# Delta attention in one fused kernel: mixing matrices transposed in SBUF by VectorE instead of placed through DRAM, gram rows ordered by chunk, first value projections moved

## The edit

The solved matrices are no longer stored to DRAM and loaded into `bd`: one `dve.transpose` of 32x32 blocks turns `m_bh` (partition = sequence and head) into `mixing` (partition = token of one of four sequences), 1,024 elements on each partition. For this the rows of the solve are ordered by chunk of sequences: the fold writes four matmuls of 256 columns in place of two of 512, each store and each load of grams is cut in four by chunk (two of the last loads are issued by ACT), and beta is loaded in four parts. The mixing matmuls have values of 32 rows x 128 columns as the loaded operand and 32 moving columns, in place of 64x64 and 64; there are 16 for a pair of heads as before. Their results go to four PSUM banks instead of two. Values 2 and 3 get other banks, value 1 and value 2 are projected earlier, and the convolution of value 0 stands ahead of the last decayed products on VectorE. The clearing of `bd` is gone, there are 14 warm-up matmuls for 26, and the output matmuls rotate over three banks.

```diff
-    WARM = 26
+    WARM = 14
...
-    bd = m.sb("bd", [P, H * NT, P])
+    mixing = m.sb("mixing", [P, 4 * K8, T])
...
-    FINAL = ((T // 2, T), (T // 4, T // 2), (0, T // 4))
+    FINAL = ((T // 2, T), (4, T // 2), (0, 4))
...
-        return (PROJ, PROJ + 1, GRAM, GRAM + 1, PROJ, PROJ + 1, PROJ, PROJ + 1)[k]
+        return (PROJ, PROJ + 1, ABC, GRAM, PROJ, PROJ + 1, PROJ, PROJ + 1)[k]
...
-        return (PROJ, PROJ + 1, GRAM, GRAM + 1)[q]
+        return (PROJ, PROJ + 1, GRAM)[(4 * k + q) % 3]
...
+        dve.wait_ge(s_mix, len(FINAL))
+        dve.transpose(mixing[:, :, :].rearrange("p n t -> p t n"),
+                      m_bh.rearrange("p s t -> p t s")).then_inc(s_mixing, 1)
...
-    def place_mixing(eng, i, groups):
-
-        first, end = FINAL[i]
-        for b4 in groups:
-            eng.dma_start(bd[T * b4 + first:T * b4 + end, :, T * b4:T * b4 + T],
-                          m_dram[b4:P:GB, first:end, :].rearrange("n s t -> s n t")).then_inc(s_bd, 16)
+    def store_grams(eng, e):
+
+        for b4 in range(GB):
+            first = T * b4 + 8 * e
+            eng.dma_start(g_dram[first:first + 8, :, :].rearrange("n s c -> s n c"),
+                          g_sb[T * b4:T * b4 + T, e % 2, :, :]).then_inc(s_gw[e], 16)
+
+    def load_grams(eng, e, chunks):
+
+        eng.wait_ge(s_gw[e], 16 * GB)
+        for b4 in chunks:
+            first = T * b4 + 8 * e
+            eng.dma_start(a_bh[first:first + 8, :, :, :].rearrange("n s a t -> n (s a t)"),
+                          g_dram[first:first + 8, :, :].rearrange("n s c -> n (s c)")).then_inc(s_ar, 16)
...
-            def load_grams(e):
-                sp.wait_ge(s_gw[e], 16 * 4)
-                sp.dma_start(a_bh[ROWS * e:ROWS * e + ROWS, :, :, :].rearrange("p s a t -> p (s a t)"),
-                             g_dram[ROWS * e:ROWS * e + ROWS, :, :].rearrange("r s c -> r (s c)")).then_inc(s_ar, 16)
-
             for e in range(LOADS):
                 sp.wait_ge(s_gev, e + 1)
-                for j in range(4):
-                    r = ROWS * e + B * j
-                    sp.dma_start(g_dram[r:r + B, :, :].rearrange("b s c -> s b c"),
-                                 g_sb[32 * j:32 * j + 32, e % 2, :].rearrange("s (b c) -> s b c", c=2 * T)).then_inc(s_gw[e], 16)
-                load_grams(e)
-            sp.wait_ge(s_cleared, 1)
-            for i, (first, end) in enumerate(FINAL):
-                sp.wait_ge(s_mix, i + 1)
-                sp.dma_start(m_dram[:, first:end, :].rearrange("r s t -> r (s t)"),
-                             m_bh[:, first:end, :].rearrange("r s t -> r (s t)")).then_inc(s_mw[i], 16)
-                sp.wait_ge(s_mw[i], 16)
-                place_mixing(sp, i, range(GB if i < len(FINAL) - 1 else 2))
+                store_grams(sp, e)
+                load_grams(sp, e, range(GB if e < LOADS - 1 else 2))
...
-            pool.memset(bd[:, :, :], 0.0).then_inc(s_cleared, 1)
...
             def sum_halves(k):
-                for o8 in range(2):
-                    pe.wait_ge(s_half, 4 * k + 2 * o8 + 2)
-                    if k % 2 == 0 and o8 == 0:
-                        wait(pe, s_gev, k // 2)
-                    j = 2 * (k % 2) + o8
-                    pe.matmul(banks[32 * j:32 * j + 32, GSUM, :], fold,
-                              pairs[:, k % 2, 2 * o8:2 * o8 + 2, :].rearrange("p q c -> p (q c)"),
-                              start=True, stop=True).then_inc(s_gsum, 1)
+                pe.wait_ge(s_half, 4 * k + 4)
+                if k % 2 == 0:
+                    wait(pe, s_gev, k // 2)
+                for b4 in range(GB):
+                    mm = pe.matmul(banks[T * b4:T * b4 + T, GSUM, N * (k % 2):N * (k % 2) + N], fold,
+                                   pairs[:, k % 2, :, 2 * T * b4:2 * T * b4 + 2 * T], start=True, stop=True)
+                mm.then_inc(s_gsum, 1)
 
             def value(k):
                 if k == 0:
                     pe.wait_ge(s_wvg[0], 16)
                 if k < 2:
                     pe.wait_ge(s_tap, tapped(K8 - 1, k))
-                elif k < 4:
-                    pe.wait_ge(s_prod, 4 * K8 - 1)
+                elif k == 2:
+                    pe.wait_ge(s_E, 2 * K8)
+                elif k == 3:
                     pe.wait_ge(s_iq, 1)
...
+                    if k == K8 - 1:
+                        value(2)
...
                 if s == LAG_PV - 1:
                     value(0)
+                if s == LAG_PV:
+                    value(1)
                 for k in now(LAG_PV):
-                    if k:
+                    if k > 2:
                         value(k)
...
                         for _ in range(WARM):
                             pe.matmul(banks[:, OUT, :], identb[:, :],
                                       diag[:, 0:BB // 2, :].rearrange("p b t -> p (b t)").bitcast(BF16), start=True, stop=True)
-                        pe.wait_ge(s_bd, 16 * GB * len(FINAL))
+                        pe.wait_ge(s_gev, LOADS)
+                        pe.wait_ge(s_mixing, 1)
                     pe.wait_ge(s_v, k + 1)
-                    pe.wait_ge(s_sg, 2)
+                    pe.wait_ge(s_sg, 2 * K8)
                     wait(pe, s_raw, k)
                     for t in range(4):
-                        for h in range(2):
-                            for r in range(2):
-                                half = slice(64 * r, 64 * r + 64)
-                                mm = pe.matmul(banks[64 * h:64 * h + 64, OUT + r, 64 * t:64 * t + 64],
-                                               v_sb[half, k, t, 64 * h:64 * h + 64], bd[half, 4 * k + t, half],
-                                               start=True, stop=True)
+                        for b4 in range(GB):
+                            rows = slice(T * b4, T * b4 + T)
+                            mm = pe.matmul(banks[:, MIXED + b4, T * t:T * t + T], v_sb[rows, k, t, :],
+                                           mixing[rows, 4 * k + t, :], start=True, stop=True)
                     mm.then_inc(s_o, 1)
...
+                if s == LAG_SILUV + 2:
+                    load_grams(act, LOADS - 1, range(2, GB))
...
-                if s == OUT_STEP:
-                    act.wait_ge(s_mw[-1], 16)
-                    place_mixing(act, len(FINAL) - 1, range(2, GB))
                 for k in past(LAG_O):
                     act.wait_ge(s_o, k + 1)
                     wait(act, s_y, 4 * (k - 3) if k > 3 else 0)
-                    act.copy(zT[:, k % 4, :].rearrange("p (t r c) -> p r t c", r=2, c=64),
-                             banks[:, OUT:OUT + 2, 0:N].rearrange("p r (t c) -> p r t c", c=64)).then_inc(s_raw, 1)
+                    act.copy(zT[:, k % 4, :].rearrange("p (t r c) -> p r t c", r=GB, c=T),
+                             banks[:, MIXED:MIXED + GB, 0:P].rearrange("p r (t c) -> p r t c", c=T)).then_inc(s_raw, 1)
...
+                for k in now(LAG_V):
+                    if k == 0:
+                        convolve_values(k)
...
-                for k in now(LAG_V):
-                    if k == 0:
-                        convolve_values(k)
```

More of the change, by code:

```diff
@@ L866, in delta_attention @@
     LOADS = 4
-    ROWS = P // LOADS
     SCALE = float(DH) ** -0.5
@@ L873, in delta_attention @@
     g_dram = nc.dram_tensor("gram", (P, T, 2 * T), F32, kind="Internal").ap()
-    m_dram = nc.dram_tensor("mixing", (P, T, T), F32, kind="Internal").ap()
     banks = m.ps("banks", [P, 8, 512])
     PROJ, ABC, GRAM, GSUM, OUT, YS = 0, 2, 3, 5, 6, 7
+    SSZ, MIXED = ABC, GRAM + 1
     SSQ = 256
@@ L939, in delta_attention @@
     s_gw = [m.sem(f"gw{i}") for i in range(LOADS)]
-    s_mw = [m.sem(f"mw{i}") for i in range(3)]
     s_adram = [m.sem(f"adram{i}") for i in range(3)]
-    s_cleared = m.sem("cleared")
-    s_solve, s_mix, s_root, s_bd = (m.sem(n) for n in ("solve", "mix", "root", "bd"))
+    s_solve, s_mix, s_root, s_mixing = (m.sem(n) for n in ("solve", "mix", "root", "mixing"))
     s_pv, s_pg, s_tap3v, s_tapv, s_vs, s_vT, s_v, s_sg = (
@@ L1002, in add_halves @@
     def add_halves(pool, k, q):
-        wait(pool, s_gsum, 2 * (k - 1) if k > 1 else 0)
+        wait(pool, s_gsum, k - 1 if k > 1 else 0)
         pool.wait_ge(s_prod, 4 * k + q + 1)
@@ L1028, in solve @@
     def solve(dve):
-        dve.wait_ge(s_ar, 16 * LOADS)
+        dve.wait_ge(s_ar, 16 * LOADS * GB)
         flat = a_bh[:, :, :, :].rearrange("p s a t -> p (s a t)")
@@ L1083, in _ @@
             sp.wait_ge(s_made, BT)
-            sp.dma_start(beta[:, :], bt[:, :]).then_inc(s_beta, 16)
+            for b4 in range(GB):
+                sp.dma_start(beta[T * b4:T * b4 + T, :],
+                             bt[:, :].rearrange("h (i j t) -> h i j t", i=2, j=GB)[:, :, b4, :]).then_inc(s_beta, 16)
             for part in range(3):
@@ L1276, in transpose_values @@
                 if k == 0:
-                    pe.wait_ge(s_E, 2 * K8)
+                    pe.wait_ge(s_prod, 4 * K8)
                 else:
@@ L1280, in transpose_values @@
```

(20 more changed lines are left out.)

2 lines of the change are left out of this document (1 added, 1 removed).

## What the kernel has to compute

```python
def _L0_attn_ref(hidden_states, Wq, Wk, Wv, conv_q, conv_k, conv_v, Wf1, Wf2, Wb, A_log, dt_bias, Wg, bg, norm_w, Wo):
    q = _short_conv(hidden_states @ Wq, conv_q).reshape(B, T, H, DK)   # likewise k, v
    q = _l2norm(q) * SCALE
    k = _l2norm(k)
    g_eff = -jnp.exp(A_log)[:, None] * jax.nn.softplus(g_grouped + dt_bias.reshape(H, NG))
    beta = jax.nn.sigmoid(hidden_states @ Wb)
    def step(S, inp):
        qt, kt, vt, gt, bt = inp
        S = S * jnp.exp(gt)[..., None]
        err = jnp.einsum('bhk,bhkv->bhv', kt, S)
        delta = bt[..., None] * (vt - err)
        S = S + kt[..., None] * delta[:, :, None, :]
        ot = jnp.einsum('bhk,bhkv->bhv', qt, S)
        return (S, ot)
    _, o = jax.lax.scan(step, S0, (tm(q), tm(k), tm(v), tm(g_eff), tm(beta)))
    gate = (hidden_states @ Wg + bg).reshape(B, T, H, DV)
    y = o * jax.nn.silu(gate)
    y = y * jax.lax.rsqrt(jnp.mean(y * y, -1, keepdims=True) + EPS) * norm_w
    return y.reshape(B, T, H * DV) @ Wo
```

## The kernel as it stood

| what | value |
|---|---|
| time, median of 3 runs | 378.85 us (376.27 to 381.57) |
| time of the profiled execution | 378.86 us, span 377.1 us on core 2, its slowest |
| spans of the 8 cores | 369.8 to 377.1 us |
| busy in the span | PE 84%, DVE 64%, POOL 55%, ACT 52% |
| granted TensorE clock, 282 to 318 us | 1.00 |
| granted TensorE clock, 318 to 324 us | 0.81 |
| granted TensorE clock, 324 to 335 us | 0.50 |
| granted TensorE clock, 335 to 341 us, 341 to 350 us | 0.97, 1.00 |

### One profiled run, no edit

One profiled execution on the slowest core, in us unless ns is written; L12 is line 12 of the kernel. 1 busy time (PEld: TensorE's weight loads), 2 busy tenths in 40 slices (PEclk: granted clock), 3 DMA queues, 4 the chain that ended last, 5 costly groups with the idle time before them and its releaser, 6 DMA issues. The chain is left out here.

```text
span 377.1 us, 7845 instructions; the slowest of 8 cores (369.8 to 377.1 us)
## 1 busy us (share of the span) xinstructions
PE 315.9 (84%) x2993; PEld 204.8 (54%) x2994; DVE 242.2 (64%) x594; ACT 194.3 (52%) x389; POOL 206.3 (55%) x288
## 2 busy tenths in 40 slices
PE   0899797998999997999988879999897767499555
PEld 0334574454564544656866657776675653378322
DVE  0555217286856679660279787999789797046875
ACT  1246556385787795353049664875274440133052
POOL 6486999678996766732118464678715000257301
PEclk9999999899999999999999698999999999579965
DMA  7999910060000000500003990211220012000000
GB/s 118 309 324 288 212 52 1 0 238 1 0 2 0 0 4 0 222 0 2 0 3 80 272 356 10 59 30 33 45 70 3 0 41 59 16 2 3 0 3 28
DMA packets 21582, 27.20 MB, mean 72 GB/s; under 512 B 10152, under 2 KB 18600, under 8 KB 19880
## 3 DMA queue, kind: packets, MB, share of 16 engines
q1 hardware_dynamic: 21016, 26.63, 24.3%
q10 hardware_dynamic: 528, 0.07, 0.1%
HBM read 24.64 MB, written 2.03 MB: 71 GB/s over the span
## 5 line engine op out<-in xcount | busy, mean ns | idle before, releaser
L433 PE MATMUL xa_wide<-xa_wk,xa_ctxT 128*128 128x512 f32 x128 | 63.3, 622 | 11.3 <-DMA xa_wk<-in_L_xattn_Wk 11.0
L523 ACT ACTIVATE xa_sq<-xa_wide 128x1024 f32<-128x1024 f32 (+1 forms) x38 | 38.8, 1023 | 31.3 <-PE xa_wide L433 29.8
L718 POOL TENSOR_TENSOR xa_rk<-xa_rk,top_minus_half 128x16 f32<-128x16 f32 x16 | 47.2, 2951 | 1.3
L568 DVE TENSOR_REDUCE xa_ssk<-xa_sq 128x8 f32<-128x1024 f32 x32 | 38.7, 1212 | 7.5 <-ACT xa_sq L523 7.4
L433 PEld LDWEIGHTS xa_wide<-xa_wk,xa_ctxT 128*128 128x128 f32 x128 | 22.9, 196 | 31.3 <-issue 29.7
L1202 PE MATMUL da_banks<-da_xnT,da_wvg 128*128 128x256 f32 x128 | 30.5, 385 | 8.1 <-ACT dw_wq L1464 6.1
L1162 POOL TENSOR_TENSOR da_pairs<-da_pairs,dw_wq 128x512 f32<-128x512 f32 x8 | 10.2, 1272 | 45.3 <-ACT da_pairs L1472 45.3
L1202 PEld LDWEIGHTS da_banks<-da_xnT,da_wvg 128*128 128x128 f32 x128 | 23.3, 190 | 13.1 <-ACT dw_wq L1464 5.8
L600 DVE CUSTOM_DVE_ANT_0 xa_ssb<-xa_scores,xa_rkb 128x257 f32<-128x257 f32 x32 | 13.6, 424 | 21.5 <-issue 15.0
L1014 POOL TENSOR_TENSOR da_kq<-da_kq,da_shifted 128x496 f32<-128x496 f32 x14 | 17.5, 1248 | 16.4 <-DVE da_kq L1512 16.4
L1006 POOL TENSOR_TENSOR da_pairs<-da_prod 128x256 f32<-128x256 f32 x32 | 22.8, 730 | 6.6 <-DVE da_prod L1534 6.2
(11 more groups left out here) (276 smaller groups left out, 709.4 us busy)
## 6 DMA issues: line engine op xcount, KB each, us to landing
dw_wk<-in_L_xattn_Wq SPq DMA_DIRECT2D x1, 2048.0 KB, 14.5
xa_wo<-in_L_xattn_Wo SPq DMA_DIRECT2D x1, 2048.0 KB, 21.0
dw_wq<-in_L_attn_Wq SPq DMA_DIRECT2D x1, 2048.0 KB, 11.3
dw_wk<-in_L_attn_Wk SPq DMA_DIRECT2D x1, 2048.0 KB, 8.5
da_wo<-in_L_attn_Wo SPq DMA_DIRECT2D x1, 2048.0 KB, 12.4
da_wvg<-in_L_attn_Wv SPq DMA_DIRECT2D x1, 2048.0 KB, 18.3
da_wvg<-in_L_attn_Wg SPq DMA_DIRECT2D x1, 2048.0 KB, 21.0
dw_wk<-in_L_ffn_w_T SPq DMA_DIRECT2D x2, 704.0 KB, 6.5
```

The costliest lines, as they stand in the source:

```text
L433: mm = pe.matmul(out, ctxT[:, use[1], i * P:(i + 1) * P], wk[:, cols], start=True, stop=True)
L523: act.activation(sq[0:rows, n % 2, :], values, ACT.Square).then_inc(s_sq, 1)
L568: dve.tensor_reduce(dst[:, 8 * half:8 * half + 8], sq[0:rows, n % 2, :].rearrange("p (h d) -> p h d", d=DH), AX.X, ALU.add).then_inc(s_red, 1)
L718: pool.tensor_tensor(rk[:, at, :], rk[:, at, :], minus_half[:, 0:H], ALU.pow).then_inc(s_rk, 1)
```

## Forecast, written ahead of the run

The prediction saw a chain of gram products, DRAM, VectorE's solve, DRAM and a PE-bound output stage. Its terms, -3.6 - 1.0 + 2.8 = -1.8 us, gave 377.0 us, range 372.5 to 380.5 us.

## On the chip

Change in run time: +0.78%.

The changed kernel takes 381.94 us (median of 20 runs), the kernel before 378.86 in as many on the same chip: a ratio of 1.0078, 95% interval 1.0055 to 1.0100, so some 3 us slower. The forecast was 377.0 us, a little faster. In some executions of either kernel the cores of one die run at a lower clock and take some per cent longer; ratios here come from the executions without that, medians from all.

What follows compares the result with a forecast made beforehand.

Steps and rivals of the forecast that it cites:

- The saved way through DRAM: Between solve and mixing: 5.4 us of store and loads go, a transpose with wait adds 1.8 us, saving 3.6 us.
- The way of the grams: Ahead of the solve: VectorE comes sooner, a gain of 0.5 us, and 0.5 us more from later values.
- The output stage: Each of 8 PE-bound rounds: mixing matmuls that load 128 columns add 0.3 to 0.7 us, 2.8 us in all.
- The clock: Ahead of the mixing: shorter warm-up, but PE idle some 4.5 us as before, so its clock falls again; no separate size.
- The strongest way to a slower kernel: Output stage: 128-column loads double mixing at both clocks (6.8 us), with a 2.2 us transpose: 381 us; no own chance given.

## Looking back

### Why the forecast failed

The change was to save a way through DRAM, and made the kernel slower by 0.8%. The main cause is that the same change lengthened two other stretches, each by more than the saving: the way of the last grams to the solve by 3.2 us and the output stage by 3.4 us (means of eight cores), against 2.8 us saved by the transpose and 2.0 us in four small stretches, which leaves 1.8 us. The median of the slowest core rose by 3.1 us, for a forecast of 1.8 us less and a range that ended at 380.5 us.

**The saved way through DRAM: right, somewhat too large.** The forecast had 5.4 us taken away and 1.8 us added, 3.6 us in all. Measured: from the last multiply to the first mixing matmul 5.34 us before and 2.57 after, 2.8 us. The term that was mis-sized is the transpose. It was taken at 1.1 us for 1,024 elements and up to 2.2 with its strides, 1.8 with the wait, and takes 2.07 us alone. The Trainium skill, "Vector Engine (DVE) Microarchitecture Reference", section "3.8 The reshape front-end and per-opcode configuration", says that the 32x32 transpose is pipelined to sustain one element per cycle and lane. The Trainium skill, "Trainium Kernel Development and Optimization", section "NeuronCore Architecture", gives the engine 0.96 GHz; worked out from the two, 1,024 elements are an estimate of 1.07 us. The trace has twice that, with both sides strided, and the trace decides.

**The way of the grams: the step that failed.** The forecast had 0.5 us won ahead of the solve, since VectorE seemed to wait 1.0 us for the load of the grams. It did not: its taps ran until 282.38 us and the solve's first instruction started at 282.29. The row that was read for the end of the taps at 281.26 counted ten instructions, as the stretch that was looked at ended there; over a longer stretch it has thirteen and 4.98 us. So the load was already 0.9 us early and could win nothing, but everything that delayed it by more than 0.9 us would be paid. The forecast named the cut of the loads and gave it no price. In its place the runs showed a loss of 3.2 us, in two parts:

- A 16 KB fetch of PE's instructions meets the end of the last store of grams, some of whose packets then come behind it. With the fetch moved away by 64 more PE instructions far ahead, the time from the store's issue to that of the load fell from 4.7 to 5.5 us to 3.5 to 3.8, and the way to the solve from 10.98 to 9.40 us. In the changed kernel without its 14 warm-up matmuls, the last store took 3.2 us on the three cores where it did not meet the third load and was through before a fetch could hold it, and 4.9 to 5.4 us on the other five, and the way to the solve 8.7 to 9.2 against 10.6 to 11.6 us. The PE instructions of the changed kernel stand in another order and number, so that the fetches come at other moments than before. The Trainium skill, "Runtime: NRT & Kernel Launch", section "Instruction fetch mechanics", says that an engine's instructions are refilled in blocks of 16 KiB, 256 instructions, by a DMA queue of the sequencer's own, and calls the cost of a boundary mostly hidden. The blocks are in this trace (24 packets of 16 KB); hidden the fetch may be for PE, but not for the transfer beside it: the same store takes 3.2 us where it meets none.
- The load of 32 rows was cut into four of 8. In the kernel before with only its loads cut so, two of the last four issued by ACT, the last packet came 3.7 to 4.3 us behind the issue for 2.2 to 2.5, and the solve 1.8 us later, 1.8 and 2.2 us on the two cores at full clock. In the trace the cut load keeps 0.57 and 0.53 of the DMA engines busy in its two busiest microseconds, the whole one 0.73; on core 4 at most 8 packets of the cut load ran at a time, on core 2 of the kernel before 16 and more of the whole one. The Trainium skill, "DMA: Bandwidth & Descriptors", section "Why a DMA increments its semaphore by 16 and not by 1", says that such a copy is spread over the largest number of engines up to 16 that divides the slowest dimension of both sides, so 8 for 8 rows. The shares of about a half and the 8 packets agree with that.

Taken one by one, the fetch (1.6 us) and the cut (1.8 us) come to about the 3.2 us that were lost. What is not parted: ACT, which issues two of the last loads, is held by the late store too, and that alone would have kept VectorE from the solve until 8.6 to 9.4 us behind the gram copy, for 7.75 before; no run has all the loads on the one queue. And the store without the 16 KB fetch still took 3.5 to 3.8 us, with the end of the third load and an 8 KB fetch of another queue beside it.

**The output stage: mechanism and size right for the mixing, but the clock came on top.** The forecast had 0.3 to 0.7 us more for each of eight rounds, 2.8 us in all, for weight loads of 128 columns. At full clock the mixing takes 1.09 us for 0.69, and a round 3.31 for 2.91: 0.4 us. The new form alone, in the kernel before, made the stage 34.5 us for 31.75, 2.8 us, and that kernel 1.15% slower (interval 0.65 to 1.65%). The changed kernel has 35.1: its first two rounds, at full clock, take 4.4 us for some 5.4 with the form alone, but on four cores later rounds pay for the half clock.

**The clock: the forecast had it fall as before, and it fell later, on costlier rounds.** The forecast took it that the shorter warm-up changed nothing, as PE would be idle for some 4.5 us ahead of the mixing in either case. In the changed kernel PE was busy with the warm-up up to the first mixing matmul. Its idle time had come earlier, on core 4 from 311.2 to 315.6, since the warm-up may start only when row 4 is done. The clock fell then, rose in the warm-up, and fell again in the second or third round. The half clock so lay on four cores on rounds that PE bounds, at 5.9 to 6.1 us for 3.3, and their stages took 36.3 and 39.0 us, while the other four took 33.2 to 33.4. This is the likely reason why the slowest core lost more than the mean: with the fetch moved away and the old warm-up put back, the mean of the cores was that of the kernel before (373.5 us), while stages of 39.1 us stood on four cores and the slowest core was 3.8 us later. Without the warm-up the stage was 36.6 us on average, with the old warm-up and the fetch moved 36.3: neither brought the even 31.5 to 32.1 us of the kernel before back. What decides between 7, 14 and 17 us at half clock on cores that run the same program stays open.

**The chances.** The strongest way to a slower kernel was said to be the doubled mixing with a slow transpose, 381 us; by its own terms (5.4 - 2.2 us saved, 1.0 us won, 6.8 us added) it gives 381.5. The time came close to that by luck: mixing and transpose were each worse than forecast by less than that or not at all, and the way of the grams, which this rival left out, made up for it. The range, up to 380.5 us, did not reach even this rival.

### What to carry to other kernels

Before a change gives a transfer another shape, find how early it is for its consumer, over a stretch long enough to hold the consumer's whole row: here 0.9 us of slack hid in a row cut short, and two costs of 1.6 and 1.8 us came out of it. Pay attention to how many rows a small DMA has, and look in the list of queues for instruction fetches beside a transfer on the critical path; 64 PE instructions more, far ahead, moved one out of it here. An engine that is given a transfer to issue stands still until the transfer's source is there: here ACT did so for 2.4 us on core 4. A saving that asks for narrower tiles on the engine that bounds the next stage must be held against all its repetitions: eight rounds of wider weight loads cost 2.8 us, as much as was saved on the DMA way that was replaced.

### What was not expected of the hardware

- An instruction fetch of 16 KB took 0.9 to 1.75 us in the two traces, and a store of 256 KB in 256-byte packets that it met 3.9 to 5.5 us for 3.2, as in most of them 16 or 32 of its 1,024 packets came behind the fetch when all others were done.
- Whether a fetch costs anything was a matter of tenths of a microsecond: of two cores in one execution with a fetch 3.3 us behind the issue, one store took 3.21 us and the other 5.32.
- A 32x32-block transpose of 1,024 fp32 elements on each partition took 2.07 us, about as long as a multiply of 2,048 elements (2.28).
- Weight loads of 32 rows x 128 columns with 32 moving columns made a group of 32 PE instructions 1.09 us long at full clock, 1.93 at half, where 64x64 with 64 moving columns took 0.69 and 1.13.
- Cores of one chip, in one execution of one program, kept the half clock for 7, 14 or 17 us.
